# A second buffer for generated row tiles, and attention waves weighed three slots behind

## The diff under test

In the generating stage the row tiles alternate between `kl` and a new `kl2`; the load of tile `n` waits for the halves of tile `n - 2` and not `n - 1`, and stands ahead of the turn in the DMA queue's step. VectorE takes the statistics first in its step and normalises right behind the table products. ScalarE splits the rows ahead of evacuating the values, and up to step 2 the weight tiles come ahead of the rows on ScalarE and GpSimd. `kl2` also serves as a fifth stage for tiles of the output weights, of which five are now loaded ahead of the keys' weights and all eight ahead of the queries'. The input `x` comes in eight pairs of steps instead of four quarters.

In attention `pt` gets three buffers (in the space of the value weights, which are done), waves are weighed and normalised three slots behind, and the turning of outputs and the loads of values move one or two slots later.

```diff
             if n != LAST_ROWS:
-                need(sp, x_low, n)
+                need(sp, x_low, n - 1)
...
-            xq = tb("xq", [P, 2, 2, HP, NB])
+            xq = tb("xq", [P, 2, 2, 2 * HC, NB])
+            kl2 = tb("kl2", [P, L])
...
+            def rows_of(n):
+                return (kl, kl2)[n % 2][:]
...
                 matrix(V)
-                x_quarter(0)
-                for n in range(4):
+                x_pair(0)
+                for n in range(STAGES):
                     out_tile(n)
                 matrix(K)
-                x_quarter(1)
+                x_pair(1)
+                for n in range(STAGES, NA):
+                    out_tile(n)
                 matrix(Q)
-                for n in range(4, NA - 1):
-                    out_tile(n)
...
                 for q in range(NCH):
+                    if q >= 1:
+                        load_rows(sp, q - 1, rows_of(q - 1))
                     if q >= 2:
                         turn_rows(sp, q - 2, xt[:], xs_rows)
                         store_rows(sp, q - 2, xs_rows)
-                    if q >= 1:
-                        load_rows(sp, q - 1, kl[:])
...
 # VectorE, step q
+                    if q >= 2:
+                        rows_statistics(dve, q - 2, rows_of(q - 2))
...
                     if q >= 2:
-                        rows_statistics(dve, q - 2, kl[:])
+                        rows_normed(dve, q - 2, rows_of(q - 2))
...
-                    if q >= 2:
-                        rows_normed(dve, q - 2, kl[:])
...
 # ScalarE, step q
+                    if q >= 2:
+                        rows_high(act, q - 2, rows_of(q - 2), xs_rows)
                     if q >= 3:
                         values_high(act, q - 3, 0)
-                    if q >= 2:
-                        rows_high(act, q - 2, kl[:], xs_rows)
...
 # attention
-        pt = sb("pt", [P, 2, 2, 4, P], F16)
+        pt = wt[:, V, 1:4].rearrange("p b f r n -> p b (f r n)")[:, :, 0:2 * 4 * P].rearrange("p b (r j t) -> p b r j t", r=2, t=P)
...
-                need(sp, pv_full, g - 1)
-                sp.dma_start_transpose(pt[:, g % 2].rearrange("p r j t -> p (r j) t"),
-                                       psp[:, g % 2].rearrange("p r n -> p (r n)")).then_inc(p_turned[g % 2], 16)
+                need(sp, pv_full, g - 2)
+                sp.dma_start_transpose(pt[:, g % 3].rearrange("p r j t -> p (r j) t"),
+                                       psp[:, g % 2].rearrange("p r n -> p (r n)")).then_inc(p_turned[g % 3], 16)
...
 # SP, slot w
-                    if w == 0 and i:
-                        load_values(i, 1)
-                        outputs_turned(i - 1, 1)
+                    if w == 2:
+                        if i:
+                            outputs_turned(i - 1, 1)
+                            load_values(i, 1)
...
-                    if w == 4 and i < LAST:
-                        load_values(i + 1, 0)
                     if w == 5:
+                        if i < LAST:
+                            load_values(i + 1, 0)
...
 # VectorE, slot w
-                    if w >= 2:
-                        normalise(i, w - 2)
+                    if w >= 3:
+                        normalise(i, w - 3)
                     elif i:
-                        normalise(i - 1, 6 + w)
+                        normalise(i - 1, 5 + w)
...
 # TensorE, slot w
-                    if w >= 2:
-                        weigh(i, w - 2)
+                    if w >= 3:
+                        weigh(i, w - 3)
                     elif i:
-                        weigh(i - 1, 6 + w)
+                        weigh(i - 1, 5 + w)
...
-            weigh(LAST, 6)
-            weigh(LAST, 7)
+            for w in range(5, WAVES):
+                weigh(LAST, w)
```

More of the change, by code:

```diff
@@ L312, in vit_block @@
             out_stages = [kl[:], xs[:].rearrange("p r n -> p (r n)").bitcast(F32), xt[:].rearrange("p r k t -> p (r k t)").bitcast(F32),
-                          kst[:].rearrange("p t h s -> p (t h s)")]
-            OUT_STAGE = (0, 1, 2, 3, 0, 1, 2, 0)
+                          kst[:].rearrange("p t h s -> p (t h s)"), kl2[:]]
+            STAGES = len(out_stages)
             ps_t = s12.enter_context(nc.psum_tensor("ps_t", [P, 2, 512], F32))
@@ L353, in vit_block @@
             SUMMED_TILES = [m * NA + k for m in SUM_ORDER for k in range(NA)]
-            EARLY_ABS = NA + 4
-            ABS_AT = {0: (12, 13), 1: (14, 15), 2: (16, 17), 3: (18, 19), 4: (20, 21), 5: (22, 23),
+            EARLY_ABS = NA + STAGES
+            ABS_AT = {0: (13, 14), 1: (15,), 2: (16, 17), 3: (18, 19), 4: (20, 21), 5: (22, 23),
                       7: (24, 25), 8: (26, 27), 9: (28, 29), 10: (30, 31)}
@@ L379, in out_tile, with x_pair @@
                 def out_tile(n):
[L380 to L386, removed]
+                    if n >= STAGES:
+                        sp.wait_ge(abs_rdy, NA + n - STAGES + 1)
+                    sp.dma_start(out_stages[n % STAGES], wo[n * P:(n + 1) * P, :]).then_inc(out_in[n], 16)
+                def x_pair(e):
+                    if e >= 2:
+                        sp.wait_ge(f1_rdy, 4 * (e - 1))
                     for part in range(2):
-                        sp.dma_start(xq[:, p % 2, part], x[part][:, hp(p)]).then_inc(x_in[p % 2], 16)
+                        sp.dma_start(xq[:, e % 2, part], x[part][:, 2 * HC * e:2 * HC * (e + 1)]).then_inc(x_in[e % 2], 16)
                 matrix(V)
-                x_quarter(0)
-                for n in range(4):
+                x_pair(0)
+                for n in range(STAGES):
                     out_tile(n)
                 matrix(K)
-                x_quarter(1)
+                x_pair(1)
+                for n in range(STAGES, NA):
+                    out_tile(n)
                 matrix(Q)
-                for n in range(4, NA - 1):
-                    out_tile(n)
                 def group_stored(g):
@@ L413, in _ @@
                     group_stored(2 * q + 1)
[L414 to L417, removed]
+                    if q >= 2 and q % 2 == 0 and q + 2 < NCH:
+                        x_pair(q // 2 + 1)
             @block.gpsimd
@@ L459, in _ @@
                     tiles = HALVES_AT.get(q, ())
+                    ahead = 1 if q > 2 else len(tiles)
                     if q >= 2:
                         inverse_root(pool, q - 2, 0)
[L462 to L466, removed]
+                    lows(tiles[:ahead])
+                    if q >= 2:
+                        rows_low(pool, q - 2, rows_of(q - 2), xs_rows)
+                    lows(tiles[ahead:])
             @block.vector
@@ L609, in _ @@
                 for q in range(NCH):
-                    p, within = q // CP, slice(q % CP * HC, (q % CP + 1) * HC)
-                    if q % CP == 0:
-                        dve.wait_ge(x_in[p % 2], 32 * (p // 2 + 1))
+                    p, e, within = q // CP, q // 2, slice(q % 2 * HC, (q % 2 + 1) * HC)
+                    if q >= 2:
+                        rows_statistics(dve, q - 2, rows_of(q - 2))
+                    if q % 2 == 0:
+                        dve.wait_ge(x_in[e % 2], 32 * (e // 2 + 1))
                     dve.wait_ge(tab_rdy, q + 1)
@@ L627, in _ @@
                         tt(f[:, q % 2], tq[:, kind].unsqueeze(2).to_broadcast([P, HC, NB, NA]),
-                           xq[:, p % 2, part, within].unsqueeze(3).to_broadcast([P, HC, NB, NA]), ALU.mult).then_inc(f1_rdy, 1)
-                    if q >= 2:
-                        rows_normed(dve, q - 2, kl[:])
+                           xq[:, e % 2, part, within].unsqueeze(3).to_broadcast([P, HC, NB, NA]), ALU.mult).then_inc(f1_rdy, 1)
                     if q >= 3:
@@ L657, in absolutes @@
                             act.wait_ge(abs_summed, n - 1)
-                        tile = out_stages[OUT_STAGE[j % NA]] if j // NA == O else staged(j)
+                        tile = out_stages[j % NA % STAGES] if j // NA == O else staged(j)
                         act.activation(ring[:, n % 2], tile, ACT.Abs).then_inc(abs_rdy, 1)
@@ L719, in _ @@
                     tiles, sums = HALVES_AT.get(q, ()), ABS_AT.get(q, ())
-                    highs(tiles[:1])
+                    ahead = 1 if q > 2 else len(tiles)
+                    highs(tiles[:ahead])
                     if q == 3:
                         act.wait_ge(ones_set, 1)
+                    if q >= 2:
+                        rows_high(act, q - 2, rows_of(q - 2), xs_rows)
                     if q >= 3:
                         values_high(act, q - 3, 0)
-                    if q >= 2:
-                        rows_high(act, q - 2, kl[:], xs_rows)
                     absolutes(sums[:1])
@@ L735, in _ @@
                         sines(q // CP + 1)
-                    highs(tiles[1:])
+                    highs(tiles[ahead:])
                     absolutes(sums[1:])
@@ L807, in vit_block @@
         ph_rdy, pl_rdy = sem("ph_rdy"), sem("pl_rdy")
-        p_turned = sems("p_turned")
```

(34 more changed lines are left out.)

## The program it belongs to

```python
h = _L0_tok_ref(log_dt, x, B, inv_A_real, A_imag, 1024)      # (16, 128, 1024)
#   V = exp(dtA[:, :, None] * ell); K = 2 * einsum('chn,hnl->chl', Cc, V).real
h = h + _L0_attn_ref(_layernorm(h), wq, wk, wv, wo)
#   rotary on queries and keys; causal softmax(q k^T / sqrt(32)) v; then @ wo.T
h = h + _L0_ffn_ref(_layernorm(h), qweight_t, wscale, bias)
#   q = round(x / (amax / 127)); (q @ qweight_t) * iscale * wscale + bias
```

## Baseline

| | before |
|---|---|
| median of 3 runs | 1110.93 us (1109.79 to 1112.11) |
| profiled execution, its time and span | 1108.56 us, 1106.7 us |
| PE busy | 909.6 us (82%) |
| DVE busy | 745.5 us (67%) |
| ACT, POOL busy | 494.8, 468.8 us |
| PE busy, 150 to 200 us (generating) | 42.52 of 50 us, granted clock 1.00 |
| PE busy, 200 to 250 us (generating) | 39.14 of 50 us, granted clock 0.90 |
| PE busy, 600 to 700 us (attention) | 93.18 of 100 us, granted clock 1.00 |

### Its profile

One profiled execution on the slowest core, in us unless ns is written; L12 is line 12 of the kernel. 1 busy time (PEld: TensorE's weight loads), 2 busy tenths in 40 slices (PEclk: granted clock), 3 DMA queues, 4 the chain that ended last, 5 costly groups with the idle time before them and its releaser, 6 DMA issues.

```text
span 1106.7 us, 18928 instructions
## 1 busy us (share of the span) xinstructions
PE 909.6 (82%) x6939; PEld 456.7 (41%) x6976; DVE 745.5 (67%) x1398; ACT 494.8 (45%) x1053; POOL 468.8 (42%) x531
## 2 busy tenths in 40 slices
PE   1436988878797996799899898999999999999465
PEld 0233554444443442344444444444444444444232
DVE  7944786867463147566777777777777777777764
ACT  7554432553433146534544544544544545545420
POOL 3054222444344423435535535535535535535441
PEclk9868999899888997999999999999999999999788
DMA  9813745463545759768777867867777868867642
GB/s 343 336 38 80 205 114 174 122 179 101 141 145 154 224 120 200 143 118 150 141 142 156 137 138 145 149 143 148 149 142 148 151 136 151 150 139 152 126 95 57
DMA packets 369307, 165.50 MB, mean 150 GB/s; under 512 B 324032, under 2 KB 350400, under 8 KB 369216
## 3 DMA queue, kind: packets, MB, share of 16 engines
q1 hardware_dynamic: 369216, 164.30, 65.9%
HBM read 50.87 MB, written 33.69 MB: 76 GB/s over the span
## 4 chain that ended last, share of the span: by engine, by line
PE 37%; DVE 12%; DMA 8%; ACT 4%; POOL 4%; issue 3%; SPq 2%; ACTq 0%; DVEq 0%
PE pj L264 31%; DMA pt<-psp 7%; PE pj L1380 3%; DVE negmax L1126 3%; DVE sc L1124 2%; POOL psp L1007 2%; ACT pr L1268 2%; PE sc L1359 1%; DVE quant L1085 1%; POOL osp L1007 1%; DVE tmp L1149 1%; PE ops L1369 1%; DVE negmax L1128 1%; ACT sinp L1249 1%; DVE tmp L205 1%
## 5 line engine op out<-in xcount | busy, mean ns | idle before, releaser
L264 PE MATMUL pj<-wt,xt 128*128 128x512 f16 x1488 | 353.5, 397 | 51.2 <-DMA xt<-xs 34.9
L1268 ACT ACTIVATE pr<-sc,negmax 128x128 f32<-128x128 f32 x512 | 146.2, 369 | 238.8 <-DVE negmax L1128 238.4
L264 PEld LDWEIGHTS pj<-wt,xt 128*128 128x128 f16 x1488 | 146.7, 101 | 233.4 <-issue 45.7
L1007 POOL TENSOR_TENSOR psp<-pr,psp 128x512 f16<-128x512 f32 x128 | 154.8, 1209 | 204.5 <-ACT psp L1272 204.5
L264 PE MATMUL pj<-wt,ot 128*128 128x512 f16 x816 | 187.1, 384 | 9.1 <-DVE tmp L1149 8.1
L264 PE MATMUL pj<-wt,xs 128*128 128x512 f16 x768 | 172.8, 379 | 2.5 <-DMA xs<-x_dram 2.5
L264 PEld LDWEIGHTS pj<-wt,ot 128*128 128x128 f16 x816 | 76.9, 98 | 104.1 <-DVE tmp L1149 14.5
L1007 POOL TENSOR_TENSOR qs<-qr,qs 128x512 f16<-128x512 f32 x64 | 74.3, 1161 | 103.0 <-ACT qs L1261 81.4
L264 PEld LDWEIGHTS pj<-wt,xs 128*128 128x128 f16 x768 | 72.2, 97 | 85.0 <-issue 2.9
L1369 PE MATMUL ops<-vh,pt 128*128 128x33 f16 x512 | 53.2, 181 | 61.5 <-DMA pt<-psp 60.9
L1104 DVE SCALAR_TENSOR_TENSOR qr<-pj,coef,sinp 128x256 f32<-128x256 f32 x64 | 30.8, 482 | 102.7 <-ACT sinp L1249 52.7
(11 more groups left out here) (161 smaller groups left out, 1359.9 us busy)
## 6 DMA issues: line engine op xcount, KB each, us to landing
kl<-k_dram SPq DMA_DIRECT2D x23, 512.0 KB, 5.1
k_dram<-kst SPq DMA_DIRECT2D x32, 256.0 KB, 6.2
x_dram<-xs SPq DMA_DIRECT2D x15, 512.0 KB, 4.5
vh_dram<-vh SPq DMA_DIRECT2D x16, 264.0 KB, 4.8
vh<-vh_dram SPq DMA_DIRECT2D x32, 132.0 KB, 2.6
wt<-in_L_attn_wv SPq DMA_DIRECT2D x8, 512.0 KB, 7.9
wt<-in_L_attn_wk SPq DMA_DIRECT2D x8, 512.0 KB, 16.2
wt<-in_L_attn_wq SPq DMA_DIRECT2D x8, 512.0 KB, 15.3
```

Source lines behind the costliest of these rows:

```text
L264: last = pe.matmul(pj[:, bank], a(k), wt[:, m, k, hf, part], start=(k, n) == (0, 0), stop=(k, n) == (NA - 1, 2))
L1007: pool.tensor_tensor(out_, full, high, ALU.subtract).then_inc(done, 1)
L1268: last = act.activation(pr[:, g % 2, j], sc[:, w % 4, j], ACT.Exp, bias=negmax[:, w, j:j + 1])
```

## Expected

TensorE was taken to bound the kernel, waiting for a transposing DMA in both changed places. From 1110.9 us, 24 (generating stage) and 28 (attention) came off and 3 (end) was added: 1062 us, between 1038 and 1088.

## On the chip

Change in run time: -6.1%.

The changed kernel takes 1042.37 us (median of four runs, 1041.79 to 1043.89), the kernel before 1110.63 us beside it. The ratio is 0.9386, with an interval of 0.937 to 0.9402. The profiled execution of the changed kernel took 1043.89 us with a span of 1042.0 us. In the code after, the lines lie a few numbers further down; `pt` is now a part of `wt` and shows as such.

A forecast was written before the change was run, and what follows sets the result against it.

The forecast's parts named there:

- TensorE's two waits for transposing DMAs: Generating stage and attention: TensorE waits 34.9 us for turned row tiles and 42.2 us for turned probabilities.
- 24 us: Generating stage: of TensorE's 34.9 us of waits for turned rows, 24 us go; turn latency and late first rows stay.
- a second row buffer: Generating stage: with two buffers the load goes about ten microseconds earlier, and the turn waits only for the products before it.
- the 54.0 us wait: Generating stage: VectorE waited 54.0 us for loads because one buffer held the tile until its halves were out.
- 28 us: Attention: a third buffer and one more five-microsecond slot exceed the longest wait for turned probabilities, 5.0 us; 28 us gained.
- other waits would grow: Attention: TensorE's other, small waits, such as 7.4 us for VectorE's quantising, will grow; 28 us is taken as gained.
- VectorE's quantising: Attention: a small TensorE wait on VectorE, 7.4 us before, expected to grow.
- one more wave weighed after the last slot: End of the kernel: one more wave is weighed with nothing to cover it, costing about 3 us.
- The way to the other side: Statistics waiting for loads delay table products and block matmuls, and later normalising delays the projection: some 1120 us; slower 0.07.
- The other fear: Attention: normalising a slot later hands the projection its turned outputs late; part of the slower case, some 1120 us.

## Looking back

### Why the prediction was right about the waits and wrong about the means

**The outcome.** The kernel went from 1110.63 to 1042.37 us, 68 us faster. Two things made most of it. In attention, weighing each wave one slot later gave 35 to 40 us: with all of attention as before the kernel took 1077.98 us, with only the slot taken back 1083.13, and with the slot kept but the third buffer taken back 1042.75. In the generating stage, which gained some 33 us with its start, issuing the next tile's load ahead of the turn (the transposing DMA) of the tile before gave half or more. Alone on the kernel before, it gave 1096.49 us, 0.9847 of the time before or about 17 us less. With one row buffer and all else changed, moving the load back behind the turn took the time from 0.9486 to 0.9671 of that before, about 21 us.

**What bounds the kernel: right.** The forecast was 1062 us, between 1038 and 1088, from TensorE's two waits for transposing DMAs. Those two waits are where most of the time came from: 34.9 to 8.4 us for turned rows, 51.8 to 13.0 us for turned probabilities. The time came out 20 us under the forecast and near the lower end of its range.

**The generating stage: the size nearly right, partly by luck, the means wrong.** The forecast took 24 us there, because a second row buffer would let the load go some ten microseconds earlier. Its steps gained 20.9 us and its start 8.1, which was not in the sum. The load does go out earlier (at 210.35 us, ahead of the turn of its step at 219.24), but the buffer is worth only a third: with one buffer and everything else changed the kernel took 1052.35 us, 10 us more than the changed kernel, and VectorE waited 8.1 us for loads instead of 54.0. Moving the load in the queue alone gave 16.0 of the 20.9 us. That the sum of the parts lies near 24 is luck. The step that failed is the reading of the 54.0 us wait as one for a buffer. The buffer came free when the low halves were done, at 219.18 us in the kernel before; the load went out at 221.97, because the turn and a store stood ahead of it in the same queue:

```profile
220.56 1.30 SPq L186 DMA_DIRECT2D x_dram<-xs  x1
221.97 0.38 SPq L170 DMA_DIRECT2D kl<-k_dram  x1
```

It then took 6.1 us (median) where it took 3.6 in the same kernel with the load issued first. The code says more: the turn ahead of the load waits for the same low halves as a single buffer does. So behind the turn the load could not have gone earlier with any number of buffers; a second buffer with the load left there was not run. The trace of before showed this order; the prediction read only the time of the turn from it.

The Trainium skill, in DMA: Bandwidth & Descriptors, section Queues, rings and completion order, says that each DMA engine consumes descriptors in the order of its ring. The trace agrees with that rule: the load behind the turn and the store took 6.1 us, the same 512 KB ahead of them 3.6.

**What the prediction did not have in the stage.** First, a new wait gave part back: the norm now stands ahead of VectorE's products, and TensorE waited 17.2 us for these, a wait that had no row in the steps before. Little is lost by it in the end: with the norm back behind the products that wait vanished, the one for turned rows rose from 8.4 to 24.2 us, and the time was 1040.86 us. Second, the stage was shortened by TensorE's clock as well. In its steps the granted clock rose from 0.92 to 0.96 and TensorE's busy time fell from 206.8 to 198.6 us. The value products show it: before, 8 of the 13 sets of 48 took 12.1 to 13.4 us at a granted clock of 0.78 to 0.87; after, 12 of 13 took 10.5 us at 1.00. Third, the first value products began 8.1 us earlier. Most of that is the order of the weight tiles, which ScalarE and GpSimd now split ahead of the rows: with that order taken back the products began at 93.5 instead of 88.0 us and the kernel took 1049.95, 5 us more by the ratios and 7.6 by the medians. The cause of the rest stays open.

**Attention: mechanism half right, the term too small.** The prediction put 28 us on a third buffer and a later slot together. The slot did it without the buffer, and the stretch from the first to the last scores fell by 34.1 us: the wait for turned probabilities shrank by 38.8 us, other waits grew by 12.0, and TensorE's busy time fell by 5.3. The buffer was no limit before: the DMA queue's engine waited 0.9 us for it, against 114.3 us for GpSimd's low halves, between 392 and 980 us. Even when the turns do wait for buffers, 76.5 us with two buffers and the later slot, TensorE does not notice (13.4 us of waits against 13.0): the longest of these waits was 3.5 us, and a slot is about five. The guess that other waits would grow held: the wait that the prediction calls VectorE's quantising went from 8.1 to 13.4 us, and the one of the scores for the exponentials from 4.1 to 10.8. By the code the first is not for quantising but for VectorE's scaling of the feed-forward products out of `pj`.

**The end: wrong.** The prediction put down three microseconds for one more wave weighed after the last slot. From the last scores to the end it took 59.6 us, against 60.1. The last wave's own turn, which lands at 1008.2 us, is what TensorE waits for there, and the extra wave seems to fit ahead of it.

**The way to the other side.** Statistics at the head of VectorE's step were feared to hold back the block products while they wait for a load. The mechanism is real: with one buffer and the load behind the turn, VectorE waited 72.4 us for loads and the steps took 250.6 us, against 242.1 before. The change avoids it, since its loads land before VectorE asks. The other fear, that normalising a slot later hands the projection its turned outputs late, did not come true: between the first and the last scores TensorE shows no wait for them.

### What to carry to other kernels

When an engine waits for a load, read three times from the timeline before buying a buffer: when the buffer came free, when the load was issued, and what its queue issued in between; moving one line of the queue gave more here than the second buffer. A buffer cannot bring a load forward past an instruction of its queue that waits for the same event. When a consumer waits for a chain of several engines and has other work, try a slot more between the two: here it took 38.8 of 51.8 us of waiting. The third buffer, for which the profile showed 0.9 us of waiting, brought nothing.

### What the runs showed of the hardware

VectorE's norm of a 128 x 1024 tile takes 0.81 us alone and 2.43 to 2.60 us when GpSimd subtracts tiles beside it, and GpSimd can be the one that is delayed, as these lines of the timeline of the kernel after show.

```profile
191.97 2.12 POOL L458 TENSOR_TENSOR wt<-wt 128x1024 f16<-128x1024 f32 x1
192.05 2.58 DVE L205 TENSOR_SCALAR kl<-kl,st 128x1024 f32<-128x1024 f32 x1 [6.95 <-POOL st L229]
...
195.69 1.21 DVE L484 TENSOR_TENSOR wf<-wf 128x1024 f32<-128x1024 f32 x1
195.80 3.08 POOL L244 TENSOR_TENSOR xs<-kl,xs 128x1024 f16<-128x1024 f32 x1 [1.72 <-ACT xs L239]
```

The norm started 0.08 us behind a GpSimd subtraction, ended 0.54 us after it and took 1.77 us longer than alone. GpSimd's row subtraction, 2.13 us elsewhere, started 0.11 us behind a VectorE sum of 1.21 us and took 3.08, 0.95 longer. The Trainium skill, in SBUF — State Buffer, section SBUF: two separate sides, describes a pair of ports that VectorE and GpSimd share as an exclusive lock, held for a whole instruction. The trace agrees roughly: the one that came second took longer by most of what the other still had to run (1.77 of 2.04 us, 0.95 of 1.10).

The order of one queue changes what its transfers take. With only the load moved ahead of the turn and the store on the kernel before, the 512 KB load took 3.6 us (median) from issue to landing instead of 6.1, and the 256 KB stores 3.4 instead of 6.2, while the turn took 5.2 instead of 4.5. In total more bytes were moved per second (149 against 136 GB/s over the steps).
